# Splitting the weighting of v over three engines, and a ring of ten lanes of six units

### What is the reference?

```python
q = (h @ Wq).reshape(n, H, DK); k = ...Wk...; v = ...Wv...
e = jnp.einsum('ehd,ehd->eh', k[src], q[dst]) / np.sqrt(DK)
m = jax.ops.segment_max(e, dst, num_segments=n)
ex = jnp.exp(e - m[dst])
z = jax.ops.segment_sum(ex, dst, num_segments=n)
attn = ex / z[dst]
a = jax.ops.segment_sum(attn[:, :, None] * v[src], dst, num_segments=n)
x = _layernorm(h + a.reshape(n, DM) @ Wo, ln1_g, ln1_b)
f = jax.nn.relu(x @ W1 + b1) @ W2 + b2
# then _layernorm(x + f, ln2_g, ln2_b), the outer residual, and a last layer norm
```

### What does the change do?

ScalarE weights three heads of v per step in place of four, VectorE two in place of four, and GpSimd the remaining three, at the head of each of its iterations and ahead of that iteration's gathers. TensorE's sum of a step now also waits for GpSimd's part. The ring goes from 8 lanes of 7 units to 10 lanes of 6: `KEEP_K` goes from 4 to 5 steps, `KEEP_V` is 20 before and after, and one semaphore per lane tells of a landed gather (10, where there were 16). The four waits ahead of a gather are made once per step, not before each of its two gathers.

```diff
-LANES, UNITS = 8, 7
+LANES, UNITS = 10, 6
 KEEP_K = LANES // 2
 KEEP_V = LANES * (UNITS - 2) // 2
-GS = 2 * LANES
+GS = LANES
...
-W_DVE, W_POOL = 4, 0
+W_DVE, W_POOL = 2, 3
...
                 def gathers(s):
+                    b = s // G
+                    if s % G == 0:
+                        wait(pool, s_idx[b % 3], 16 * (b // 3 + 1))
+                    wait(pool, s_redd, s - KEEP_K + 1)
+                    wait(pool, s_reda, s - KEEP_K + 1)
+                    wait(pool, s_pv, s - KEEP_V + 1)
                     for n in (2 * s, 2 * s + 1):
-                        b = n // J
-                        if n % J == 0:
-                            wait(pool, s_idx[b % 3], 16 * (b // 3 + 1))
-                        wait(pool, s_redd, s - KEEP_K + 1)
-                        wait(pool, s_reda, s - KEEP_K + 1)
-                        wait(pool, s_pv, s - KEEP_V + 1)
                         pool.indirect_dma_start(out=row_at(n), out_offset=None, in_=kv_tab,
...
                 for it in range(STEPS + LAG):
+                    u = it - LAG
+                    if u >= 0:
+                        j = 2 * u % J
+                        wait(pool, s_wts, u // G + 1)
+                        wait(pool, s_oht, u + 1)
+                        vp = v_at(u)[:, :, W_DVE:W_DVE + W_POOL, :]
+                        wp = wts[:, u // G % 2, :].rearrange("p (h j) -> p j h", h=HEADS)[:, j:j + 2, W_DVE:W_DVE + W_POOL]
+                        nc.gpsimd.tensor_tensor(vp, vp, wp.unsqueeze(3).to_broadcast([P, 2, W_POOL, DZ]), ALU.mult).then_inc(s_wp, 1)
...
                         wait(pe, s_wd, u + 1)
+                        wait(pe, s_wp, u + 1)
                         wait(pe, s_wa, u + 1)
...
                         wait(act, s_wd, G * (b - 1))
+                        wait(act, s_wp, G * (b - 1))
```

### What does the profiler show before the change?

How to read it: one execution, slowest core, us unless ns; L and a number is a source line. 1 busy time by engine, 2 the same in 40 slices (tenths; PEclk the granted TensorE clock), 3 DMA queues, 4 the chain that set the end, 5 groups by cost and what they waited for, 6 DMA issues and landing times. The chain is left out here.

```text
span 2819.5 us, 52645 instructions
## 1 busy us (share of the span) xinstructions
PE 2466.1 (87%) x9682; PEld 1424.9 (51%) x9682; DVE 2304.0 (82%) x4426; ACT 2023.0 (72%) x11321; POOL 1229.8 (44%) x1211
## 2 busy tenths in 40 slices
PE   9999999688888888888878888888888885999997
PEld 3444444245555555555545555555555554555554
DVE  5113222399999999999989999999999995899997
ACT  1111111399999999899989999999999985444443
POOL 2001000355554555455544555555545540556565
PEclk9999999899999999999999999999999999999998
DMA  4444332588887888788878888888878871344433
GB/s 171 155 116 165 116 118 112 203 290 273 275 271 252 275 281 273 250 271 273 276 243 254 279 272 268 263 270 272 277 251 273 270 256 55 116 127 124 129 120 93
DMA packets 250170, 608.22 MB, mean 216 GB/s; under 512 B 56179, under 2 KB 92147, under 8 KB 249758
## 3 DMA queue, kind: packets, MB, share of 16 engines
q0 software_dynamic: 130960, 435.20, 46.4%
q1 hardware_dynamic: 117774, 167.97, 20.3%
q10 hardware_dynamic: 1152, 2.10, 0.2%
HBM read 735.92 MB, written 176.96 MB: 324 GB/s over the span
## 5 line engine op out<-in xcount | busy, mean ns | idle before, releaser
L573 POOL DMA_INDIRECT ring<-kv_tab,idx x880 | 900.9, 1024 | 861.9 <-PE ps_a L656 604.6
L656 PE MATMUL ps_a<-ring,oht 128*128 128x260 f32 x3520 | 880.4, 393 | 198.2 <-DVE R L785 115.0
L690 ACT ACTIVATE ring<-ring 128x64 f32<-128x64 f32 x3520 | 843.6, 243 | 84.3 <-DVE ring L712 76.5
L679 ACT ACTIVATE ring<-ring,wts 128x65 f32<-128x65 f32 x3520 | 884.8, 337 | 0.0
L656 PEld LDWEIGHTS ps_a<-ring,oht 128*128 128x128 f32 x3520 | 640.4, 191 | 463.0 <-issue 381.8
L607 PE MATMUL ps_qx<-qr,oh 128*128 x2640 | 657.5, 386 | 108.7 <-DVE oh L791 60.4
L690 ACT ACTIVATION_READ_ACCUMULATOR ring<-ring 128x1 f32 x3520 | 665.0, 189 | 0.0
L712 DVE TENSOR_TENSOR ring<-ps_qx,ring 128x1024 f32<-128x1024 f32 x440 | 535.9, 1218 | 37.5 <-PE ps_qx L607 21.2
L607 PEld LDWEIGHTS ps_qx<-qr,oh 128*128 128x128 bf16 x2640 | 256.3, 100 | 381.4 <-issue 159.2
L785 DVE SCALAR_TENSOR_TENSOR R<-R,keep_t,ps_a 128x520 f32 x440 | 329.1, 748 | 38.2 <-issue 17.3
L799 DVE TENSOR_TENSOR ring<-ring,wts 128x520 f32<-128x520 f32 x440 | 302.0, 686 | 0.0
(11 more groups left out here) (149 smaller groups left out, 2388.6 us busy)
## 6 DMA issues: line engine op xcount, KB each, us to landing
qr<-q_d SPq DMA_DIRECT2D x440, 384.0 KB
a_d<-R SPq DMA_DIRECT2D x440, 260.0 KB
locb<-loc_d SPq DMA_DIRECT2D x220, 128.0 KB
kv_tab<-ring SPq DMA_DIRECT2D x49, 516.0 KB, 2.7
ring<-in_x SPq DMA_DIRECT2D x98, 256.0 KB, 2.7
q_d<-ring POOLq DMA_DIRECT2D x49, 384.0 KB, 2.6
ring<-kv_tab,idx POOLq DMA_INDIRECT x880, 5.6
ring<-a_d SPq DMA_DIRECT2D x49, 260.0 KB, 3.5
```

What stands on the lines that cost most here:

```text
L573: pool.indirect_dma_start(out=row_at(n), out_offset=None, in_=kv_tab, in_offset=bass.IndirectOffsetOnAxis(ap=idx[:, b % 3, n % J:n % J + 1 ...
L656: ins = nc.tensor.matmul(ps_a[:, n, 0:W // 2], oht[:, u % 2, i, :], vv[:, i, 4 * n:4 * n + 4, :].rearrange("p h d -> p (h d)"), start=(i = ...
L679: ins = nc.scalar.activation(vv[:, i, h, :], vv[:, i, h, :], ACT.Copy, scale=wts[:, u // G % 2, h * J + j + i:h * J + j + i + 1])
L690: ins = nc.scalar.activation(prod, prod, ACT.Copy, accum_out=est[:, s // G % 2, h, j + i:j + i + 1])
```

### How long did it take before?

| | |
|---|---|
| time, median of 3 | 2827.57 us (2821.05 to 2828.13) |
| the profiled execution, time / span | 2821.73 us / 2819.5 us |
| busy share of the span: PE, DVE, ACT, POOL | 87%, 82%, 72%, 44% |
| weighting of v by VectorE (line 799), first and last start | 576.0 us, 2372.0 us |
| gathers (line 573), first and last start | 527.8 us, 2322.2 us |
| a gather from issue to landing, min / median / max | 3.1 / 5.6 / 9.4 us |

### What did the forecast say?

VectorE alone was to bound the edge stage: 3.71 us of work plus 0.13 us idle, 3.84 to 3.87 us a step with waits on GpSimd. Saving 0.25 us over 440 steps, 110 us, gave 2717 us, range 2665 to 2790.

### What happened to the run time?

Run time went down by 1.5%.

The changed kernel takes 2785.11 us (median; 2774.36 to 2789.43) against 2827.85 us before: ratio 0.9848, 95% interval 0.9816 to 0.988. It is faster by 43 us, where 110 were forecast. The profiled execution took 2774.36 us with a span of 2772.2 us.

What follows compares the result with a forecast made beforehand.

Steps and rivals of the forecast that it cites:

- VectorE's work: Edge stage: VectorE's weighting falls from 520 to 260 elements, taking about 0.27 us off a step and leaving 3.71 us.
- ScalarE and GpSimd: Edge stage: ScalarE drops two of eight weightings, 0.50 us, leaving 3.45 us a step; GpSimd has 3.1 us, below VectorE.
- VectorE alone sets the step: 3.71 us plus the 0.13 us that it idles now: Edge stage: VectorE's work plus its present idle time make a step of 3.84 to 3.87 us.
- The mechanism of the gain: Edge stage: the change lightens both full engines, VectorE and ScalarE, and gains 110 us over 440 steps.
- The DMA share: Edge stage: the DMA engines' busy share would go from 0.85 to about 0.92 and not bind yet.
- The way to a slower kernel: Edge stage: GpSimd and VectorE hold each other up, GpSimd's queue takes 4.3 us a step, about 2905 us; slower 0.10.

### Why was the prediction right in its work and wrong in its time?

The main cause of the measured outcome: the change shortened VectorE's work as forecast, by 0.25 us a step or 110 us in all, but 66 us of that went into new idle time (0.28 us a step where it was 0.13), in which the engines wait for loads that SyncE issued late. SyncE issues these loads as one in-order queue, and in every batch of eight steps a burst of ten small DMAs stands ahead of them. With the eight mask loads of a batch merged into one DMA, the changed kernel took 2678.06 us in place of 2785.11; with SyncE then held up again for 3.2 to 3.7 us a batch by 56 instructions that move nothing, 2781.34 us.

- **VectorE's work: right.** The forecast was 3.71 us of work a step, with 0.27 us off the weighting. Measured: 3.735 us, the weighting at 415 ns where it took 686.
- **ScalarE and GpSimd: right.** ScalarE was forecast at 3.45 us a step and is busy 866.11 us over 249 steps, 3.48 us. GpSimd was forecast at 3.1 us of work and is busy 765.05 us over 249 steps, 3.07 us; its multiply took 849 ns where 970 were estimated, a gather 1077 where 1020 were. The multiply was to end during VectorE's next product; only 96 of 249 ended inside a product, but TensorE waited for it no more than 2.2 us in 1000.
- **"VectorE alone sets the step: 3.71 us plus the 0.13 us that it idles now": this step failed, by the size of the idle term.** The term was carried over as a constant, 0.13 us with up to 0.03 us more for GpSimd, and it measured 0.28 us. The forecast of 2717 us goes by a step of 3.87 us, and the step measured 4.02; over 440 steps that is 64 us, of which 53 are idle time (0.28 against 0.16) and 11 are work (3.735 against 3.71). It takes 2717 us to 2781, against 2785.11 measured. SyncE's queue was not among the engines weighed, though the waits of the kernel before already showed TensorE waiting for q loads, 25 us in 1000. Those idle 0.13 us were not a fixed overhead but for the most part SyncE's lateness: with the masks merged in the kernel before they fell to 0.04 us a step and the time to 2781.37 us.
- **Why a shorter step made it worse.** SyncE's work hardly changed (3.19 and 3.18 us a step), and the same merging of masks gave the kernel before 44 us and the changed one 107. After a burst SyncE is late by several microseconds and catches up only by what a step leaves it over its own work; its q issues stand 3.1 and 3.0 us apart in the median. By an estimate from these, a step of 4.12 us wins back 1.0 us of the delay and one of 3.84 us only 0.8. This account is argued and no run varied the step alone, but the traces bear it out: a q load that loads a block was issued 7.3 us before TensorE was ready for it before and 5.0 us in the changed kernel (medians), while it took 4.4 and 5.3 us to land. All of TensorE's waits for q loads between 1000 and 2000 us in the changed kernel were for loads issued within 16 us of a burst.
- **The mechanism of the gain: right, and its size too once SyncE is out of the way.** With merged masks on both sides the change is worth 103 us (2781.37 to 2678.06); 110 were forecast.
- **The DMA share: right in that the engines do not bind.** About 0.92 was forecast; the share was 0.84 after, and 0.88 in the kernel of 2678 us. In that kernel q loads still landed 5.7 us after their issue, no faster than the 5.3 us of the changed kernel, and TensorE waited for them 12.5 us in 1000 where it had waited 49.2. They landed in 4.4 us before; with the new ring and the old weighting in 5.1 us, at an unchanged time. During one long wait for a late load the DMA engines were full, at a share of 0.98, so transport can make a late issue dearer, but it is not what made it late.
- **The way to a slower kernel: it did not come, but this kernel does not test it.** The fear was that GpSimd's multiply holds up a TENSOR_SCALAR of VectorE, as one in the finish stage took 1.46 us beside it. The trace bears that out there: of the 49 instructions of that line in the kernel before, 46 began beside a GpSimd instruction and took 1.39 to 1.47 us, and three began with GpSimd idle and took 0.54 to 0.55. One of the three, and the GpSimd multiply that began after it:

```profile
2807.07 0.54 DVE L1087 TENSOR_SCALAR ring<-ring,Fm 128x512 f32<-128x512 f32 x1
2807.23 1.50 POOL L996 TENSOR_TENSOR ring<-ring,gain 128x512 f32<-128x512 f32 x1 [3.20 <-DVE ring L1080]
```

In the edge stage of the changed kernel none of VectorE's 275 TENSOR_SCALARs ran beside GpSimd's multiply, which starts when the transposed one-hot matrix is ready and so after them. What ran beside it was the product of q and k, and it took 1214 ns there and 1216 ns elsewhere (medians).
- **The ring: neutral alone.** With the new ring and the old weighting the kernel took 2824.35 us, ratio 0.9993 (0.9977 to 1.0009). The new weighting in the old ring was not tried.

The Trainium skill, "DMA: Bandwidth & Descriptors", section "Issuing engines are not separate DMA queues", says that issuing from several engines at once "will only save the time on the sequencer it takes to initiate the DMA, which is usually small relative to the DMA itself". A q load agrees with that: its issue takes 0.39 us and its data land 5.3 us after it. But the issue time was not small for what it held up: 0.457 us for a mask load, eight in a row ahead of a load that a step of 4 us waits for. The Trainium skill, "DMA: Bandwidth & Descriptors", section "Anatomy of one DMA — SWDGE (gpsimd) path", says that DMA engines do not wait on semaphores, and that any semaphore wait happens on the issuing sequencer. The trace agrees: SyncE itself waited 60.6 us in 1000 for VectorE's additions ahead of the stores, with the next q load behind each store in the queue.

### What carries over to other kernels?

Idle time of the bounding engine is not a constant to be added: before summing, ask of each wait whose clock it runs on, and count the issuing queue (register loads, arithmetic, DMA issues) as an engine with its own busy time a step. An in-order queue with bursts needs room in every step to catch up, so making the compute engine faster can turn a hidden burst into stalls, as it did in this kernel. The cures were cheap: eight small loads as one DMA (107 us), or the same loads spread over four steps (some 80 us).

### What did the runs show of the hardware?

- A DMA issue on SyncE cost 0.34 us on average for 8 mask rows, 0.46 us for 16, and 0.71 us for 128 rows in one DMA, so the time grows far less than the rows do.
- Two register loads in a row, of two registers and of one, are recorded with 0.476 and 0.310 us, where one load of all three took 0.705 us: the split cost only 0.08 us.
- A TENSOR_SCALAR of VectorE on 128x512 f32 took 0.54 us with GpSimd idle at its start and 1.46 us when it began beside GpSimd's work, in the finish stage.
- A long wait can cost TensorE's clock as well. Windows of the changed kernel around the wait that ended at 1412.55 us:

```profile
1385.00:1405.00 20.00, 18.10 (x82) 11.60 (x81) 19.76 (x42) 18.59 (x122) 16.18 (x17) 1.00 0.79 242
1405.00:1412.50 7.50, 0.60 (x3) 0.19 (x1) 3.10 (x6) 4.50 (x27) 6.35 (x7) 0.78 0.98 317
1412.50:1416.50 4.00, 3.95 (x11) 2.32 (x12) 1.17 (x1) 0.00 (x0) 0.00 (x0) 0.56 0.97 367
1416.50:1420.00 3.50, 3.50 (x18) 2.54 (x17) 2.32 (x6) 3.41 (x22) 0.00 (x0) 1.00 0.10 36
```

The granted clock was 1.00 while TensorE was 18.10 of 20 us busy, fell in the wait and was 0.56 in the 4 us after it, mostly the 1.2 GHz level; the six q matmuls there took 2.74 us where the six at 1506.97 us, at a granted clock of 1.00, took 1.46. So this wait was paid a second time after it ended.
